# First inputs from two queues, contexts 3 and 4 and the later scratch fills asked for later, their rounding moved behind the first exponentials

## The chip, the cores and the metric

One Trainium2 chip, eight of its cores. Every core runs the same program on its own rows of the tokens (token `core + 8 i` of each sequence); no core talks to another. The metric is the device time of one execution, in microseconds (us), which is that of the slowest core. Every core has five engines with a queue of instructions each: PE (matmuls), DVE (vector), ACT (scalar functions), POOL (GpSimd) and SP, which only issues transfers. Engines wait for one another through semaphores only.

## The reference, cut to what matters

A block of two decoder layers on x of 4 x 512 x 256 in float32. The first half of the program, where the change lies, is a cross attention with relative positions over a context of the same size, 16 heads of 16:

```
qp = layernorm(x) @ Wq.T + bq;  kp = ctx @ Wk.T + bk;  vp = ctx @ Wv.T + bv
scores = (qp + r_w_bias) . kp * scale
pe     = pos_enc @ r_kernel                       # per head
rel    = (qp + r_r_bias) . pe * scale
scores = scores + rel_shift(rel) - causal * 1e7   # rel_shift skews each row by its own number
x      = x + tanh(g) * (softmax(scores) @ vp @ Wo.T + bo)
```

After it come a mixture of 8 experts (linear), a second cross attention over the same context with a mask on the keys, a small attention across the four sequences and a second mixture of experts (gelu).

## The kernel before

**Order of the work.** `schedule()` writes one list of steps, `STEPS`. Every engine walks through the same list and does its own part of each step, so the list sets the order on each queue, SP's and POOL's too. The prologue (the steps ahead of `attend`) loads the inputs, normalises x, forms the queries, the position terms and the first keys and values. `attend` then emits 32 units per attention (one unit is the core's 64 tokens of one sequence by two heads, 128 x 512 scores); a unit runs through `scores` (PE fills one of four banks, DVE adds the skewed term and takes the row's least, L1263), `exponentials` (ACT, L1044), `turn_p` (PE transposes, L799) and `weigh`. Keys and values of the later contexts are fillers between the units, `beside` puts further steps at given units.

**Contexts.** The four sequences' contexts are called 0 to 3 in the code (1 to 4 in the title). `load_context(b)` (L528) is one SP transfer of 512 KB. Step `split_context b` makes two parts of it: ACT rounds it into `ctx_high` (L1031), POOL subtracts into `ctx_low` (L676). `keys b` and `values b` on PE need both. Before the change the transfers of contexts 0, 1 and 2 are issued at the start, that of 3 in step `load_rest`; `split_context 2` and `3` are steps of the prologue, and 3 is its last step. ACT does its parts in the list's order: `split_context 3`, then the high part of `keys (1, 0)` (L976), then `exponentials 0`. DVE's part of `keys (1, 0)` (L1212) needs ACT's, and stands ahead of `scores 2` and `scores 3` on DVE; PE's `relative_group 4` needs the banks that those two release.

**The skew.** The relative term is made in groups of four units (`relative_group`, L722 and L729), copied from the banks by ACT and DVE into `rel` (L947), written by SP into a DRAM scratch row by row (L592, two transfers for each two units, called r = 0, 1, ...) and read back by POOL with a shifted row length (step `skewed r`, L660) into `skew`. Part of every scratch row has to hold a large negative number: `write_negs` (L537) fills eight scratch tensors from `negs`, four at the start and four in `load_rest`. SP waits ahead of the write of r = 0 for the first four fills, and ahead of r = 4 for all eight (L586).

**First inputs.** SP issues, in this order: x, const, wq, r_kernel (`rk`), positions (`pos`), wk, context 0, wv, context 1, bv, four fills, context 2. ACT issues only the four small `biases` transfers (L955, 1 KB each). ACT's first steps are: `wq_pairs` (L967, needs wq), `xT` (L984), `wk_high` (L1025, needs wk), `rel_query` (L1003, needs DVE's `query_f`). DVE's: the norm of x, then two additions on `biases` (L1183), then `rk_pairs` (L1195, needs rk), then `query_f` (L1235, needs PE's queries), all in that order. PE's `queries` (L760) need `wq_pairs` and `xT`; its `positions` (L739) need `rk_pairs` and `pos`. POOL makes `wk_low` (L671) once `wk_high` is there.

Of the kernel before, what the change touches and what calls it, by code (L numbers as in the profile page):

```python
# [43 lines left out]
ROWS = 2  # L44
# [31 lines left out]
def chunked(w):  # L76
    return w.rearrange("(c p) n -> p c n", p=P)
# [3 lines left out]
def schedule():  # L81
    def both(kind, n):
        return [(kind, n, half) for half in range(2)]
# [8 lines left out]
    s += [("query_parts", 1, 1), ("query_rest", 1, 1), ("load_rest",), ("skewed", 0), ("skewed", 1), ("split_context", 1)]  # L92
    s += both("keys", 0) + relative_group(2) + [("skewed", 2), ("skewed", 3), ("split_context", 2)] + both("values", 0) + relative_group(3)
    s += [("split_context", 3)]
# [14 lines left out]
    beside[MASK_AT] += [("mask",)]  # L109
    beside[FIRST_BLOCK[1]] += [("load_late",)]  # L110
# [28 lines left out]
FIRST_BLOCK_AT = [0, 1, 1, 2, 3, 4, 5, 6, 7, 8, 8, 9, 10]  # L139
MASK_AT = SLOTS * (B - 1) + 4  # L140
# [127 lines left out]
def program(nc, io, out):  # L268
# [5 lines left out]
    with stack:  # L274
# [142 lines left out]
        negs_set, negs_written, skew_set = sem("negs_set"), sem("negs_written"), sem("skew_set")  # L417
# [101 lines left out]
        def _(sp):  # L519
# [4 lines left out]
            sp.dma_start(rk[:, :, :], chunked(io["r_kernel"])).then_inc(rk_loaded, 16)  # L524
            sp.dma_start(pos[:, :, :], chunked(io["pos_T"])).then_inc(pos_loaded, 16)
# [11 lines left out]
            def write_negs(sets):  # L537
                for i in sets:
                    sp.dma_start(shifted_rows(i, L, TAIL), bcast(negs[:, :], [[0, ROWS], [1, TAIL]])).then_inc(negs_written, 16)
# [3 lines left out]
            load_context(2)  # L543
# [5 lines left out]
            for step in STEPS:  # L549
                kind = step[0]  # L550
                if kind == "load_rest":
                    write_negs(range(SETS, DRAM_SETS))
                    load_context(3)
                    sp.dma_start(bo[:, :], io["L0_bo"]).then_inc(bo_loaded, 16)
# [25 lines left out]
                elif kind == "relative" and step[1] % ROWS == ROWS - 1:  # L580
# [4 lines left out]
                    if r % DRAM_SETS % SETS == 0:  # L585
                        sp.wait_ge(negs_written, 16 * min(r + SETS, DRAM_SETS))  # L586
# [35 lines left out]
        def _(pool):  # L622
# [11 lines left out]
            for step in STEPS:  # L634
# [15 lines left out]
                elif kind == "skewed":  # L650

                    r = step[1]
                    pool.wait_ge(rel_written[r % SETS], 16 * SPANS * (r // SETS + 1))
# [297 lines left out]
        def _(act):  # L951
            for p in range(PAIRS):
                own = io["const"]
                rows = bass.AP(own.tensor, own.offset + p * C_ALL + C_BQ, [[PAIRS * C_ALL, ROW], [1, BIASES]])
                act.dma_start(biases[quarter(p), :], rows).then_inc(biases_loaded, 16)  # L955
# [511 lines left out]
```

## Time and profile before

| | us |
|---|---|
| median of 3 runs | 347.14 (347.08 to 347.88) |
| the profiled execution | 347.31 |
| its slowest core's span (core 5) | 345.3 |
| spans of the eight cores | 325.3 to 345.3 |
| PE busy on core 5 | 290.6 (84%) |
| DVE, ACT, POOL busy | 203.9, 159.7, 72.1 |
| chain that ended last, by engine | PE 54%, DVE 22%, issue 8%, DMA 6%, ACT 4%, SP's queue 3% |

The time of an execution is that of its slowest core plus what lies around the span, here 347.31 less 345.3, about 2.0 us. In the rows, "idle before <- X" in brackets is the time that the engine stood still before an instruction and what ended it. PEclk is the clock that TensorE was granted, as a share of full speed.

### The profile page before, as it was taken

The page shows a single profiled execution, that of the slowest core. Times are in us where ns is not written, and L with a number is a line of the kernel's source. Part 1 is how long each engine was busy: PE and PEld are TensorE (multiplying, and loading weights), DVE is VectorE, ACT ScalarE, POOL GpSimd, SP SyncE. Part 2 cuts the span into 40 slices and gives each one's busy share as a digit, 9 for nine tenths or more (in the row PEclk, how much of TensorE's full clock was granted, in tenths as well). Part 3 has the DMA queues.
Part 4 walks back from the last instruction along what each step waited for, and adds up shares of the span by engine and source line. Part 5 has one row for each costly group of instructions (what it writes and reads, how often), then busy time and mean ns, then how long its engine had stood idle before and what let it go on. Part 6 is the DMA issues. An engine that isn't in the chain of part 4 may idle for free.

```text
span 345.3 us, 5699 instructions; the slowest of 8 cores (325.3 to 345.3 us)
## 1 busy us (share of the span) xinstructions
PE 290.6 (84%) x1996; PEld 219.9 (64%) x1996; DVE 203.9 (59%) x497; ACT 159.7 (46%) x319; POOL 72.1 (21%) x82
## 2 busy tenths in 40 slices
PE   7878749989997978996699779878878897879996
PEld 6456437857675756684477658756645355668995
DVE  2586235663634353746637575588683789898433
ACT  3545053534543314332346543476851685956431
POOL 3525451120142011003300000001000473542000
PEclk9958667866676866887599998899995799989999
DMA  6979995589276603300000500799400000000000
GB/s 171 292 202 204 228 229 153 158 215 282 79 182 132 206 0 93 121 0 3 0 2 1 161 31 2 217 313 286 161 2 1 2 0 0 1 2 0 17 0 15
DMA packets 26123, 35.95 MB, mean 104 GB/s; under 512 B 2800, under 2 KB 18800, under 8 KB 25968
## 3 DMA queue, kind: packets, MB, share of 16 engines
q1 hardware_dynamic: 23856, 29.30, 30.3%
q0 software_dynamic: 2048, 6.29, 8.2%
q8 instruction: 16, 0.26, 0.3%
q14 instruction: 11, 0.09, 0.1%
q10 hardware_dynamic: 192, 0.00, 0.0%
HBM read 27.01 MB, written 8.59 MB: 103 GB/s over the span
## 4 chain that ended last, share of the span: by engine, by line
PE 54%; DVE 22%; issue 8%; DMA 6%; ACT 4%; SPq 3%; POOL 1%; DVEq 0%; ACTq 0%; POOLq 0%
PE bank L784 7%; PE bank L771 7%; PE bank L799 7%; PE bank L792 6%; PE bank L908 5%; PE bank L722 5%; DMA ctx<-in_ctx_T 4%; PE bank L887 4%; PE bank L815 3%; PE bank L850 3%; DMA wk<-in_L_WkT 2%; DVE xn L1172 2%; DVE w_low L1372 2%; DVE probs L1263 2%; PE bank L893 1%
## 5 line engine op out<-in xcount | busy, mean ns | idle before, releaser
L1044 ACT ACTIVATE probs<-probs,small 128x512 f32<-128x512 f32 x64 | 46.0, 718 | 13.8 <-DVE small L1263 13.7
L799 PE MATMUL bank<-const,probs 128*128 128x128 f32 (+2 forms) x256 | 47.8, 291 | 4.1 <-ACT turned_p L937 3.1
L799 PEld LDWEIGHTS bank<-const,probs 128*128 128x128 f32 (+2 forms) x256 | 33.3, 149 | 23.3 <-issue 14.1
L641 POOL TENSOR_SCALAR small<-small 128x1 f32<-128x1 f32 (+1 forms) x11 | 2.4, 223 | 155.2 <-DVE small L1159 155.2
L937 ACT ACTIVATE turned_p<-bank 128x512 f32<-128x512 f32 (+1 forms) x42 | 22.7, 544 | 18.3 <-PE bank L799 17.9
L660 POOL DMA_DIRECT2D skew<-scr_rel x32 | 19.0, 599 | 40.4 <-DVE small L1263 29.4
L1263 DVE CUSTOM_DVE_ANT_0 probs<-bank,skew 128x512 f32<-128x512 f32 x32 | 20.8, 687 | 9.5 <-PE bank L722 9.4
L722 PE MATMUL bank<-pos_parts,rel_query 32*128 32x512 f32 x96 | 15.9, 579 | 11.8 <-DVE small L1263 7.8
L686 POOL TENSOR_TENSOR w_low<-w,w_high 128x1024 fp32r<-128x1024 f32 x8 | 21.2, 2671 | 16.3 <-ACT w_high L1092 16.3
L1263 DVE CUSTOM_DVE_ANT_0 probs<-bank,mask_f 128x512 f32<-128x512 f32 x32 | 21.7, 689 | 4.7 <-PE bank L722 4.5
L792 PE MATMUL bank<-wo,wi 128*128 128x256 f32 x64 | 21.9, 503 | 2.2 <-DVE attended L1282 2.1
L722 PE MATMUL bank<-keys,query 32*128 32x512 f32 x192 | 19.7, 456 | 4.7 <-ACT rel L947 2.4
L784 PE MATMUL bank<-wv_high,ctx_high 128*128 128x256 f32 x64 | 21.5, 336 | 1.5 <-DVE attended L1282 1.5
L784 PE MATMUL bank<-wv_high,ctx_low 128*128 128x256 f32 x64 | 20.0, 313 | 0.0
L784 PE MATMUL bank<-wv_low,ctx_high 128*128 128x256 f32 x64 | 20.0, 313 | 0.0
L792 PEld LDWEIGHTS bank<-wo,wi 128*128 128x128 f32 x64 | 15.6, 253 | 6.1 <-issue 3.2
L722 PEld LDWEIGHTS bank<-pos_parts,rel_query 32*128 32x128 f32 x96 | 7.8, 251 | 17.3 <-DVE small L1263 9.9
L771 PE MATMUL bank<-ctx_high,wk_high 128*128 128x512 f32 x32 | 17.8, 556 | 0.8 <-DVE keys L1212 0.8
L1372 DVE TENSOR_TENSOR w_low<-w,w_high 128x1024 fp32r<-128x1024 f32 x8 | 16.1, 2031 | 1.9 <-ACT w_high L1093 1.3
L815 PE MATMUL bank<-turned_p,values 128*32 128x128 f32 (+2 forms) x512 | 16.7, 277 | 0.0
L784 PEld LDWEIGHTS bank<-wv_high,ctx_high 128*128 128x128 f32 x64 | 14.4, 225 | 3.6 <-DVE attended L1282 2.2
L1015 ACT ACTIVATE folded_high<-bank 128x512 fp32r<-128x512 f32 x8 | 4.8, 598 | 25.0 <-PE bank L792 25.0
(161 smaller groups left out, 678.5 us busy)
## 6 DMA issues: line engine op xcount, KB each, us to landing
w<-in_w SPq DMA_DIRECT2D x16, 512.0 KB, 10.2
scr_rel<-rel SPq DMA_DIRECT2D x16, 256.0 KB, 4.0
skew<-scr_rel POOLq DMA_DIRECT2D x16, 256.0 KB, 5.3
ctx<-in_ctx_T SPq DMA_DIRECT2D x4, 512.0 KB, 10.2
scr_rel<-rel SPq DMA_DIRECT2D x16, 128.0 KB, 3.3
skew<-scr_rel POOLq DMA_DIRECT2D x16, 128.0 KB, 4.3
wi<-in_L_WiT SPq DMA_DIRECT2D x8, 256.0 KB, 4.6
wo<-in_L_Wo SPq DMA_DIRECT2D x8, 256.0 KB, 5.9
```

The costliest lines, as they stand in the source:

```text
L660: pool.dma_start(skew[r % SETS][first:first + span, :, 0:SPAN * (t + 1)], rows).then_inc(skew_loaded[r % SETS], 16)
L686: pool.tensor_tensor(w1_low[:, e, :, :], w1[:, e, :, :], w1_high[:, e, :, :].bitcast(F32), ALU.subtract).then_inc(w1_split, 1)
L722: mm = pe.matmul(psum(unit_step)[:, :], left[quarter(p), half, lefts, columns], right[quarter(p), half, rights, :], start=(i == 0), stop=( ...
L771: mm = pe.matmul(to[:, :], w[:, c, half * P:(half + 1) * P], rows[:, c, b * L:(b + 1) * L], start=(c + i == 0), stop=(c == KC - 1 and i == ...
L784: mm = pe.matmul(to[:, k * D:(k + 1) * D], rows[:, c, at:at + P], w[:, c, :], start=(c + i == 0), stop=(c == KC - 1 and i == len(terms) - 1))
L792: mm = pe.matmul(to[:, half * D:(half + 1) * D], wi[e % 4][:, c, half * P:(half + 1) * P], wo[e % 4][:, c, :], start=(c == 0), stop=(c == ...
L799: mm = pe.transpose(to[:, at:at + size], probs[u % 6][first:P, k * P:(k + 1) * P], const[first:P, C_IDENT + first:C_IDENT + P])
L815: pe.matmul(to[rows, first:P], values[b][:, k, at:at + 2 * DH], turned_p[(PAIRS * g + p) % 6][:, start:start + size], start=(k == 0), stop ...
L937: ins = eng.tensor_copy(to, src) if on_vector(u) else eng.activation(to, src, ACT.Copy)
L1044: act.activation(probs[u % 6][:, :], probs[u % 6][:, :], ACT.Exp, bias=bias, scale=-1.0, accum_out=acc).then_inc(exp_done, 1)
L1263: dve.tensor_tensor_reduce(probs[u % 6][:, :], psum(step)[:, :], other, 1.0, MOST, ALU.add, ALU.min, to).then_inc(drains(step), 1)
L1372: dve.tensor_tensor(w2_low[:, e, :, :], w2[:, e, :, :], w2_high[e // 4][:, e % 4, :, :].bitcast(F32), ALU.subtract)\
```

## The change

Five things change, all in the order of issue; no instruction that computes is added or taken away.

- `rk` and `pos` are issued by ACT, ahead of its four `biases` transfers, and no longer by SP between wq and wk.
- Context 2 is issued by SP after the writes of r = 0 to 3 (step `load_context 2`), no longer at the start. Context 3 and `bo` are issued in a step beside unit 0, after the writes of r = 4 to 7.
- The second four scratch fills are issued in a step of their own after the writes of r = 4 and 5.
- `split_context 2` moves from the prologue to behind `keys (1, 0)` in unit 0, `split_context 3` from the end of the prologue to unit 6.
- The wait for the fills leaves SP's writes and goes to POOL's reads, ahead of `skewed 0` (first four) and `skewed 4` (second four), on two semaphores.

```diff
-    s += [("query_parts", 1, 1), ("query_rest", 1, 1), ("load_rest",), ("skewed", 0), ("skewed", 1), ("split_context", 1)]
-    s += both("keys", 0) + relative_group(2) + [("skewed", 2), ("skewed", 3), ("split_context", 2)] + both("values", 0) + relative_group(3)
-    s += [("split_context", 3)]
+    s += [("query_parts", 1, 1), ("query_rest", 1, 1), ("load_context", 2), ("skewed", 0), ("skewed", 1), ("split_context", 1)]
+    s += both("keys", 0) + relative_group(2) + [("skewed", 2), ("skewed", 3), ("write_negs",)] + both("values", 0) + relative_group(3)
...
+    beside[0] += [("load_context", 3), ("split_context", 2)]
+    beside[SPLIT_3_AT] += [("split_context", 3)]
...
+SPLIT_3_AT = 6
...
-        negs_set, negs_written, skew_set = sem("negs_set"), sem("negs_written"), sem("skew_set")
+        negs_set, negs_written, skew_set = sem("negs_set"), sems("negs_written", DRAM_SETS // SETS), sem("skew_set")
...
-            sp.dma_start(rk[:, :, :], chunked(io["r_kernel"])).then_inc(rk_loaded, 16)
-            sp.dma_start(pos[:, :, :], chunked(io["pos_T"])).then_inc(pos_loaded, 16)
...
-                    sp.dma_start(shifted_rows(i, L, TAIL), bcast(negs[:, :], [[0, ROWS], [1, TAIL]])).then_inc(negs_written, 16)
+                    sp.dma_start(shifted_rows(i, L, TAIL), bcast(negs[:, :], [[0, ROWS], [1, TAIL]])).then_inc(negs_written[i // SETS], 16)
...
             write_negs(range(SETS))
-            load_context(2)
...
-                if kind == "load_rest":
+                if kind == "load_context":
+                    load_context(step[1])
+                    if step[1] == B - 1:
+                        sp.dma_start(bo[:, :], io["L0_bo"]).then_inc(bo_loaded, 16)
+                elif kind == "write_negs":
                     write_negs(range(SETS, DRAM_SETS))
-                    load_context(3)
-                    sp.dma_start(bo[:, :], io["L0_bo"]).then_inc(bo_loaded, 16)
...
-                    if r % DRAM_SETS % SETS == 0:
-                        sp.wait_ge(negs_written, 16 * min(r + SETS, DRAM_SETS))
...
                     r = step[1]
+                    if r % SETS == 0 and r < DRAM_SETS:
+                        pool.wait_ge(negs_written[r // SETS], 16 * SETS)
                     pool.wait_ge(rel_written[r % SETS], 16 * SPANS * (r // SETS + 1))
...
         def _(act):
+            act.dma_start(rk[:, :, :], chunked(io["r_kernel"])).then_inc(rk_loaded, 16)
+            act.dma_start(pos[:, :, :], chunked(io["pos_T"])).then_inc(pos_loaded, 16)
             for p in range(PAIRS):
```

## Rows read from the trace of the kernel before

**Rows 1.** Spans and granted TensorE clock, three of the eight cores

```profile
core 4: 344.4 us, clock 0.827
core 5: 345.3 us, clock 0.831
core 6: 325.3 us, clock 0.927
```

**Rows 2.** Chain of waits of core 5: start us, us, what

```profile
30.69 13.98 DMA ctx<-in_ctx_T
```

**Rows 3.** Timeline of ACT, core 5: start us, us, what, idle before

```profile
44.70 1.06 ACT L1031 ACTIVATE ctx_high<-ctx 128x1024 fp32r<-128x1024 f32 x1 [9.04 <-DMA ctx<-in_ctx_T]
```

**Rows 4.** Timeline of PE, core 5

```profile
35.70 1.36 PE L722 MATMUL bank<-keys,query 32*128 32x512 f32 x10 [1.53 <-ACT rel L947]
...
47.78 2.25 PE L722 MATMUL bank<-pos_parts,rel_query 32*128 32x512 f32 x10 [5.77 <-DVE small L1263]
```

**Rows 5.** Timeline of PE, core 4

```profile
46.95 2.25 PE L722 MATMUL bank<-pos_parts,rel_query 32*128 32x512 f32 x10 [6.94 <-DVE small L1263]
```

**Rows 6.** Transfers of ctx: time from issue to landing

```profile
DMA to landing us min/median/max: 8.8/10.2/14.0
```

**Rows 7.** Timeline of SP's queue, core 5

```profile
27.00 3.64 SPq L539 DMA_DIRECT2D scr_rel<-negs  x4
30.69 0.65 SPq L529 DMA_DIRECT2D ctx<-in_ctx_T  x1
...
41.59 26.59 SPq L592 DMA_DIRECT2D scr_rel<-rel  x16
```

**Rows 8.** Waits of SP's queue, core 5: us in total, times, longest

```profile
SPq L586 <- DMA scr_rel<-negs: 9.7, 1, 9.7
```

**Rows 9.** Busy time by stretch, core 5: PE, PEld, DVE, ACT, POOL, PEclk, DMA

```profile
46.80:53.40 6.60, 5.62 (x29) 4.56 (x29) 3.36 (x8) 3.30 (x9) 3.66 (x5) 0.50 0.91 216
...
173.50:175.50 2.00, 2.00 (x16) 1.72 (x14) 0.00 (x0) 0.44 (x1) 0.00 (x0) 0.81 0.00 0
177.00:206.00 29.00, 24.54 (x245) 19.02 (x243) 19.42 (x63) 17.24 (x42) 0.80 (x2) 1.00 0.20 58
```

**Rows 10.** Timeline of ACT, core 5, its start

```profile
7.00 1.14 ACT L967 ACTIVATE wq_pairs<-wq 128x512 f32<-128x512 f32 x1 [2.01 <-DMA wq<-in_L_WqT]
...
11.54 1.14 ACT L1025 ACTIVATE wk_high<-wk 128x512 fp32r<-128x512 f32 x1 [2.93 <-DMA wk<-in_L_WkT]
12.57 0.63 ACT L1003 ACTIVATE rel_query<-query_f 128x512 fp32r<-128x512 f32 x1
...
21.65 0.63 ACT L1003 ACTIVATE query<-query_f 128x512 fp32r<-128x512 f32 x1 [3.10 <-DVE query_f L1235]
```

**Rows 11.** Timeline of DVE, core 5

```profile
7.84 0.23 DVE L1183 TENSOR_TENSOR small<-biases 128x2 f32<-128x2 f32 x2 [0.49 <-DMA biases<-in_const]
9.01 0.62 DVE L1195 COPY rk_pairs<-rk 128x512 f32<-128x512 f32 x1 [0.94 <-DMA rk<-in_r_kernel]
11.00 1.00 DVE L1235 TENSOR_SCALAR query_f<-bank,small 128x256 f32<-128x256 f32 x2 [1.36 <-PE bank L760]
13.23 1.69 DVE L1243 TENSOR_TENSOR rel_query<-query_f,rel_query 128x512 fp32r<-128x512 f32 x1 [1.24 <-ACT rel_query L1003]
...
22.32 0.69 DVE L1243 TENSOR_TENSOR query<-query_f,query 128x512 fp32r<-128x512 f32 x1 [0.70 <-ACT query L1003]
```

**Rows 12.** Timeline of POOL, core 5

```profile
12.83 1.53 POOL L671 TENSOR_TENSOR wk_low<-wk,wk_high 128x512 fp32r<-128x512 f32 x1 [3.63 <-ACT wk_high L1025]
```

**Rows 13.** Timeline of ACT, core 0

```profile
10.13 1.13 ACT L1025 ACTIVATE wk_high<-wk 128x512 fp32r<-128x512 f32 x1 [1.54 <-DMA wk<-in_L_WkT]
...
19.71 0.63 ACT L1003 ACTIVATE query<-query_f 128x512 fp32r<-128x512 f32 x1 [2.59 <-DVE query_f L1235]
```

**Rows 14.** DMA issues of core 5's first 12 us: KB, us from issue to landing

```profile
pos<-in_pos_T SPq DMA_DIRECT2D x1, 512.0 KB, 7.6
```

**Rows 15.** Timeline of SP's queue, core 5, its start

```profile
2.71 0.47 SPq L525 DMA_DIRECT2D pos<-in_pos_T  x1
```

## The prediction

> **What bounds the kernel now.** I read the spans first. The slowest cores, 5 and 4, take 345.3 and 344.4 us at a mean clock of 0.83, core 6 takes 325.3 at 0.927 [rows 1]: the same program, so the two slow cores' lower clock is worth some 20 us, and the sum has to be made on them. Then the chain of waits. Through the first 48 us it is no engine's own work: its longest piece is the transfer of context 3, 13.98 us [rows 2]. ACT's timeline says whom that holds: ACT stands 9.04 us for it, until 44.70 [rows 3]. Behind ACT's rounding stand ACT's high part of keys (1, 0), DVE's low part of it, DVE's scores 2 and 3, and PE's relative_group 4, which needs their banks. PE therefore stands 5.77 us until 47.78 on core 5 [rows 4] and 6.94 on core 4 [rows 5]. Nobody needs context 3 there: PE's keys 3 is ten units away. The wait is one of order, and PE is the engine that runs nearly without a gap afterwards.
>
> Why the transfer is late: SP issues four fills at 27.00 and takes 3.64 us for them, then context 3 at 30.69, and it lands at 44.7, the slowest of the four contexts (8.8 to 14.0 us) [rows 6, 7]. A second wait of order is on SP: it stands 9.7 us for the fills ahead of the write of r = 4, which goes out at 41.59 [rows 7, 8].
>
> The stand costs twice. From 46.80 to 53.40 the granted clock on core 5 is 0.50 (1.2 GHz), behind a PE that had stood still; in 173.50 to 175.50 it is 0.81 and from 177.00 it is 1.00 (2.4 GHz) [rows 9].
>
> **The change part by part**, on core 5, with core 4 beside it.
>
> 1. *Context 3 no longer ahead of the exponentials.* ACT's order becomes keys (1, 0), split of context 2, exponentials 0. DVE gets keys (1, 0) as soon as PE has made it. PE's stand of 5.77 (core 4: 6.94) goes. Next late is DVE on scores 3: behind PE's keys (1, 0) stand one instruction of ACT and three of DVE in a row, some 2.7 us at the 0.69 of a 128x512 in [rows 11]. PE made both keys and two relative matmuls between 37.06 and 42.01 [rows 4], so keys (1, 1) covers about 2.2 of it; I add 0.5.
>
> 2. *The clock behind the stand.* From 47.78 to 53.40 are 5.6 us at 0.50. At 0.81 the same work takes 5.6 x 0.50 / 0.81 = 3.5, so 2.1 us go (I take the same for core 4). Bounds: 0, if PE's later gaps draw the low clock anyway, and 2.8 if it were 1.00.
>
> 3. *Context 2 asked for later.* It is issued behind the writes of r = 3, at about 27, where the fills stood. ACT reaches its split after keys (1, 0), at 38 to 39 (37.06, less part 5, plus 2.2 and ACT's part). It lands 8.8 us later at best, 14.0 at worst: 36 to 41 [rows 6]. The near row is 8.8 to 10.2, as no fill stands ahead of it: no wait, or under 1 us. At 14.0 ACT stands 3 us, but PE has keys (1, 1), relative_group 4 and half of values 1, some 6 us, before it needs exponentials 0, so the cost for PE is between 0 and 1. Its rounding (1.06 on ACT [rows 3]) is only moved; POOL's part is first needed by keys 2. I take 0.
>
> 4. *Context 3, bo and the fills later.* The fills are issued after the write of r = 5 (about 31 to 35), r = 6 and 7 after them, context 3 at about 38. Landing within 14 is 52; ACT's split in unit 6 comes at about 60: the write of r = 11, whose relative term is of that unit, ended before at 41.59 + 26.59 = 68.18 [rows 7], less the gain. The fills landed within 11 us of their last issue (41.59 less 30.64 [rows 7]), so at about 46; POOL waits for them ahead of skewed 4 and behind it are skewed 5 and the low part of context 3, first needed by scores 8 and keys 3 after 60. Cost 0. The cover is some 8 us; past it each us of lateness is PE's.
>
> 5. *The fills' wait leaves SP.* The write of r = 4 goes out 10 us earlier. Nobody waited for it. But r = 3's write loses the fills behind it: PE stood 1.53 us at 35.70 because ACT's copy of the relative term waited for r = 3's write [rows 4]. I take 1.5 (bounds 0 and 1.5). Core 4 has no such wait.
>
> 6. *First inputs from two queues.* Two effects of opposite sign. wk is asked for two issues earlier (2 x 0.5 us [rows 15]), and ACT stood 2.93 us for it [rows 10]. What an early wk is worth shows on core 0, where it was there at 10.13 instead of 11.54: POOL's wk_low no longer lies on DVE's rel_query, which took 1.69 us beside it and its like 0.69 alone [rows 11, 12], and ACT reached the first `query` at 19.71 instead of 21.65 [rows 10, 13]. So the gain is at most 1.9. Against it: wq and x now share the engines with rk and pos, and ACT stood 2.01 us for wq already [rows 10]; above all, biases lie behind 768 KB on ACT's queue. DVE waits for them ahead of rk_pairs and query_f, and did at 7.84 [rows 11]. On SP's queue rk and pos took from 7.00 (wq landed) to 2.71 + 7.6 = 10.3 (pos landed), 3.3 us [rows 10, 14, 15]. So biases land between 7.84 + 3.3 = 11.1 and, if the rings halve each other's rate, 7.84 + 6.6 = 14.4. I take 12: bias additions 0.2, rk_pairs 0.6, query_f 1.0 end at about 14.0 instead of 12.0. ACT's rel_query then starts at 14.0 instead of 12.57, DVE's takes 0.7 instead of 1.69: net loss about 0.5. Bounds: a gain of 1.9, and at 14.4 a loss of 2.9.
>
> The Trainium skill ("DMA: Bandwidth & Descriptors", Rules for kernel authors) says that spreading transfers over SP, ACT and GpSimd does not raise the bandwidth, since they share 16 engines, and only saves issue time. By that rule part 6 has 1.0 us of earlier wk at best and the late biases in full. The same page (Queues, rings and completion order) says that each DMA engine takes one packet of a queue in turn, so four small transfers behind a long one each wait a turn; both rules lean to the upper bound.
>
> 7. *The clock's change at 176.* Work that lay up to 8 us behind that point is now done ahead of it, at 0.81 instead of 1.00, if the point stays where it is: 24.54 of 29.00 us were busy [rows 9], so 8 x 0.19 x 0.85 = 1.3 (bounds 0 and 1.5).
>
> **Sum.** Core 5: -5.8 + 0.5 - 2.1 - 1.5 + 0.5 + 1.3 = -7.1, to 338.2. Core 4: -6.9 + 0.5 - 2.1 + 0.5 + 1.3 = -6.7, to 337.7. Core 5 stays the slowest. The profiled execution took 347.31, 2.0 over its span, and lies 0.17 over the median shown: 338.2 + 2.0 - 0.2 = 340.0.
>
> **The rivals.**
>
> - *Biases late* (12 in 100). The upper end of part 6: biases at 14.4 or later, with wq late as well. DVE's wait on them is there already [rows 11], which speaks for it. Against: 3.3 us between them and the sum's case. 2.3 us more, and the chain may not win it back: 342.5 to 344.
> - *The wait only changes its name* (8 in 100). Context 2 or the fills land later than any row shows, because the writes of r = 4 to 7 and the fills now run beside it; ACT stands ahead of exponentials 0 or POOL ahead of skewed 4. Against: the covers of parts 3 and 4. It gives back 3 to 6 us: 343 to 346.
> - *More than forecast* (10 in 100). Part 6 gains 1.9, nothing is lost to parts 1 and 7: 338.2 - 2.4 - 0.5 - 1.3 = 334.0, so 335.8 in time; if the cores kept 1.00 throughout, core 6's 325 shows the floor.
> - *Slower by the clock* (4 in 100). PE's gap goes, PE's activity rises, and the 0.81 stretch of cores 4 and 5 does not end at 176 us but runs on. Its place is 177.00 onwards, where 24.54 of 29.00 us are busy [rows 9]. Price: cores 5 and 6 differ by 20.0 us [rows 1], put to the 160 us or so of the stretch, 0.125 us for each. It turns the gain of 7.1 over once the stretch runs some 57 us further; to the end of the kernel, with PE gating half of what is left, it costs 10: 350. Against: in the rows the stretch already holds through PE's stand and its end follows none of PE's waits that the change touches.
> - *No change* (3 in 100). The gain is all taken back by parts 3, 4 and 6 at their worst together: 346 to 348.
>
> The Trainium skill ("TensorE: Matmul & The Clock Gate", Part 1) puts a level of 13/16 of the full clock down to a current limit of the die, held while dense matmuls on several cores last. By that rule, the trace agrees on the level (0.81), and a busier PE can only lengthen the stretch: the rival above.
>
> **How the numbers follow.** My forecast has 63 in 100. Its own range: part 6 from -1.9 to +2.9, part 5 from 0 to -1.5, part 2 from 0 to -2.8, part 7 from 0 to 1.5; taken together not all at one end, 336 to 343.5. With the neighbours, so that no more than 2 in 10 is left out: 335.5 to 344.3. A measurement of this kernel tells 0.3% from no change, 1.04 us. Faster than 346.1 are the forecast, the first three rivals and no part of the last two: 0.93; within 0.3%, 0.03; slower, 0.04.
>
> **What would show it.** Right: on core 4 and 5 no wait of ACT for ctx over 1 us ahead of the first exponential, and PE's wait of 5.77 and 6.94 us ahead of its ten relative matmuls under 1 us; granted clock above 0.50 in the 6 us behind them; L586's wait gone from SP's list. DVE's wait on biases ends at 11 to 14; the first exponential starts near 40, where before ACT stood until 44.70. Wrong: DVE's wait on biases ending past 15, wq_pairs past 9, a wait of POOL for scr_rel<-negs followed by PE waiting for scores 8, a clock of 0.81 past 180 us, or a span of core 4 and 5 that fell by less than 3 us.

## The result, and the profile after

The changed kernel took 330.83 us (330.28 to 332.03, 4 runs), the kernel before 347.11 beside it (345.15 to 347.88, 4 runs): a ratio of 0.9525, interval 0.9475 to 0.9575, so 16.3 us less, where 7.1 had been forecast. Whether a core falls to a granted clock of 0.81 (the level of [rows 9]) differs by chip and by execution, it comes to neighbouring cores (0 and 1, 2 and 3, ...) together, and most of the gain here is that it no longer comes in the first half of the kernel.

The spans and mean granted clocks of the changed kernel, to be read against [rows 1]:

```profile
core 1: 328.2 us, clock 0.912
...
core 4: 327.2 us, clock 0.911
core 5: 322.6 us, clock 0.915
core 6: 320.4 us, clock 0.931
```

Cores 4 and 5 were 19 to 20 us over core 6 and at 0.83; now all eight lie between 320.4 and 328.2 at 0.911 to 0.931. The first thing to see is that the slow cores are gone, not that each core is faster.

**Where on the span.** The first exponential (ACT's first `probs<-probs,small`) is the landmark behind all that the change moved:

| core | 0 | 1 | 2 | 3 | 4 | 5 | 6 | 7 |
|---|---|---|---|---|---|---|---|---|
| first exponential before | 45.92 | 45.00 | 44.91 | 43.49 | 45.40 | 46.23 | 44.85 | 43.46 |
| after | 39.40 | 41.97 | 38.33 | 40.13 | 42.20 | 38.05 | 38.25 | 42.36 |
| span before | 327.9 | 331.9 | 339.7 | 340.0 | 344.4 | 345.3 | 325.3 | 329.0 |
| span after | 324.8 | 328.2 | 322.1 | 324.9 | 327.2 | 322.6 | 320.4 | 327.3 |
| gained up to the landmark | 6.5 | 3.0 | 6.6 | 3.4 | 3.2 | 8.2 | 6.6 | 1.1 |
| gained behind it | -3.4 | 0.7 | 11.0 | 11.7 | 14.0 | 14.5 | -1.7 | 0.6 |

Up to the landmark all cores gain, 4.8 us on average. Behind it cores 0, 1, 6 and 7, which had no 0.81 before, gain nothing (-1.0 on average); cores 2 to 5, which had it from 14 to 16 us up to 175 or 176, gain 12.8. Cores 0 and 6 even lose behind the landmark, and PE's clock has a part in it: between 177 and 206 us the mean granted clock of both was 1.00 and is 0.88 (core 0, before and after, columns as in [rows 9]):

```profile
177.00:206.00 29.00, 23.33 (x203) 18.61 (x204) 20.38 (x66) 13.23 (x32) 1.59 (x4) 1.00 0.36 108
```

```profile
177.00:206.00 29.00, 23.75 (x192) 19.20 (x192) 18.84 (x62) 12.66 (x32) 0.80 (x2) 0.88 0.41 125
```

PE's first matmul of the second attention's queries splits this once more, before and after, on core 5:

```profile
171.54 1.88 PE L760 MATMUL bank<-xT,wq_pairs 128*128 128x128 f32 x8
```

```profile
150.25 1.16 PE L761 MATMUL bank<-xT,wq_pairs 128*128 128x128 f32 x8
```

From the first exponential to there core 5 took 125.3 us before (171.54 - 46.23) and takes 112.2 after; from there to the end 173.8 and 172.35. So core 5's 22.7 us are 8.2 + 13.1 + 1.4. Core 6 took 112.05 for the middle part already before. The stretch by windows on core 5, before and then after (columns as in [rows 9]):

```profile
24.00:173.50 149.50, 126.36 (x807) 95.29 (x807) 76.05 (x185) 55.31 (x119) 35.73 (x42) 0.72 0.54 135
```

```profile
24.00:173.50 149.50, 129.49 (x999) 99.13 (x999) 87.94 (x222) 67.33 (x148) 36.76 (x44) 0.91 0.53 143
```

PE is busy for about as long (126.4 and 129.5 us) but gets through 999 matmuls instead of 807 in it: the granted clock is 0.91 instead of 0.72.

**The stand of PE is gone.** PE of core 5 at the place of [rows 4], and ACT's rounding of contexts 2 and 3 beside [rows 3]:

```profile
33.29 1.60 PE L723 MATMUL bank<-keys,query 32*128 32x512 f32 x12 [0.86 <-ACT rel L948]
...
38.65 1.56 PE L723 MATMUL bank<-pos_parts,rel_query 32*128 32x512 f32 x10 [0.38 <-DVE small L1266]
```

```profile
37.10 1.05 ACT L1034 ACTIVATE ctx_high<-ctx 128x1024 fp32r<-128x1024 f32 x1
38.05 0.71 ACT L1047 ACTIVATE probs<-probs,small 128x512 f32<-128x512 f32 x1
...
52.50 1.05 ACT L1034 ACTIVATE ctx_high<-ctx 128x1024 fp32r<-128x1024 f32 x1
```

Neither rounding has a bracket, so ACT waits for no context; PE's ten relative matmuls wait 0.38 us instead of 5.77, and start at 38.65 instead of 47.78. The clock behind them is 1.00 where it was 0.50:

```profile
41.00:47.00 6.00, 6.00 (x48) 4.81 (x46) 3.78 (x9) 2.97 (x8) 1.40 (x3) 1.00 1.07 280
46.80:53.40 6.60, 6.48 (x49) 4.79 (x46) 4.67 (x11) 4.55 (x9) 1.15 (x2) 1.00 0.91 223
```

SP's queue and POOL's wait for the fills, core 5, beside [rows 7, 8]:

```profile
26.79 0.63 SPq L529 DMA_DIRECT2D ctx<-in_ctx_T  x1
29.74 2.61 SPq L591 DMA_DIRECT2D scr_rel<-rel  x4
32.39 3.34 SPq L539 DMA_DIRECT2D scr_rel<-negs  x4
35.83 3.31 SPq L591 DMA_DIRECT2D scr_rel<-rel  x4
39.18 1.78 SPq L529 DMA_DIRECT2D ctx<-in_ctx_T  x1
```

```profile
45.60 2.34 POOL L661 DMA_DIRECT2D skew<-scr_rel  x4 [5.00 <-DMA scr_rel<-negs]
```

SP no longer waits; POOL does, 5.0 us, ahead of `skewed 4`. Nobody feels it: PE's next wait of any size is 1.28 us at 60.83.

**The start is later on seven of eight cores.** The first `query` on ACT was at 19.71 to 21.83 (mean 20.9) and is at 21.56 to 25.72 (mean 23.4). Core 1, the slowest now, shows how (DVE, then ACT):

```profile
7.14 0.43 DVE L1161 BATCH_NORM_STATS2 small<-x 128x6 f32<-128x256 f32 x1 [7.14 <-DMA x<-in_x]
...
11.94 0.23 DVE L1186 TENSOR_TENSOR small<-biases 128x2 f32<-128x2 f32 x2 [1.58 <-DMA biases<-in_const]
12.09 0.62 DVE L1198 COPY rk_pairs<-rk 128x512 f32<-128x512 f32 x1
16.75 0.99 DVE L1238 TENSOR_SCALAR query_f<-bank,small 128x256 f32<-128x256 f32 x2 [4.03 <-PE bank L761]
```

```profile
1.79 4.20 ACTq L958 DMA_DIRECT2D biases<-in_const  x4
6.02 1.28 ACT L963 ACT_TABLE_LOAD   x1 [6.02 <-issue]
...
11.05 1.12 ACT L970 ACTIVATE wq_pairs<-wq 128x512 f32<-128x512 f32 x1 [2.22 <-DMA wq<-in_L_WqT]
...
25.72 0.63 ACT L1006 ACTIVATE query<-query_f 128x512 fp32r<-128x512 f32 x1 [2.92 <-DVE query_f L1238]
```

On this core x landed at 4.70, biases were added at 8.12, `wq_pairs` stood at 7.73 and `query_f` at 11.57 before. With a second queue beside it, x itself lands 2.4 us later here, and everything with it. Two sets of cores are to be seen: x at 4.1 to 4.5 (cores 0, 2, 5, 6) and at 6.2 to 7.1 (1, 3, 4, 7), where before it was there at 3.5 to 4.7 on all eight. The late ones are exactly one of each pair of neighbours. The profiles of e2, e5, e12, f1 and f4 below, which have `rk` and `pos` ahead of the biases on ACT's queue too, show the same, though not always the same one of the two.

### The profile page after: what moved, and what is told of

Its sections match the earlier page's. It is cut to its first block, busy times and chain, and to the rows that moved or that the text cites. A ratio compares the mean times of both kernels' runs of the same rounds, so it can differ in the third digit from the quotient of the medians.

```text
span 328.2 us, 5698 instructions; the slowest of 8 cores (320.4 to 328.2 us)
## 1 busy us (share of the span) xinstructions
PE 272.7 (83%) x1996; PEld 206.8 (63%) x1996; DVE 202.1 (62%) x497; ACT 158.9 (48%) x319; POOL 72.5 (22%) x82
## 4 chain that ended last, share of the span: by engine, by line
PE 53%; DVE 25%; issue 10%; ACT 5%; DMA 4%; POOL 2%; SPq 1%; DVEq 0%; ACTq 0%; POOLq 0%
PE bank L772 7%; PE bank L785 7%; PE bank L800 6%; PE bank L909 5%; PE bank L793 5%; PE bank L723 4%; PE bank L888 4%; DVE probs L1266 3%; PE bank L816 3%; DVE xn L1175 3%; PE bank L851 3%; DMA scr_rel<-rel 2%; DMA x<-in_x 2%; PE bank L761 2%; PE bank L894 2%
## 5 line engine op out<-in xcount | busy, mean ns | idle before, releaser
L1047 ACT ACTIVATE probs<-probs,small 128x512 f32<-128x512 f32 x64 | 45.8, 716 | 13.3 <-DVE small L1266 13.2
L800 PE MATMUL bank<-const,probs 128*128 128x128 f32 (+2 forms) x256 | 45.5, 281 | 4.0 <-ACT turned_p L938 3.1
L938 ACT ACTIVATE turned_p<-bank 128x512 f32<-128x512 f32 (+1 forms) x42 | 22.7, 542 | 14.3 <-PE bank L800 14.3
L661 POOL DMA_DIRECT2D skew<-scr_rel x32 | 19.1, 600 | 23.9 <-DVE small L1266 11.7
L785 PE MATMUL bank<-wv_high,ctx_high 128*128 128x256 f32 x64 | 19.9, 311 | 3.1 <-DVE attended L1285 2.1
L751 PE MATMUL bank<-const,xn 128*128 128x128 f32 x20 | 5.2, 362 | 19.4 <-DVE xn L1175 19.3
L772 PE MATMUL bank<-ctx_high,wk_high 128*128 128x512 f32 x32 | 16.4, 513 | 3.6 <-issue 2.8
L793 PE MATMUL bank<-wo,wi 128*128 128x256 f32 x64 | 17.2, 415 | 2.3 <-DVE attended L1285 2.2
L785 PE MATMUL bank<-wv_high,ctx_low 128*128 128x256 f32 x64 | 18.6, 291 | 0.0
L723 PE MATMUL bank<-pos_parts,rel_query 32*128 32x512 f32 x96 | 12.8, 456 | 5.9 <-DVE pos_parts L1215 2.7
L751 PEld LDWEIGHTS bank<-const,xn 128*128 128x128 f32 x20 | 2.6, 175 | 21.8 <-DVE xn L1175 17.7
L785 PEld LDWEIGHTS bank<-wv_high,ctx_high 128*128 128x128 f32 x64 | 12.7, 199 | 5.0 <-DVE attended L1285 2.8
L793 PEld LDWEIGHTS bank<-wo,wi 128*128 128x128 f32 x64 | 12.4, 203 | 4.9 <-issue 3.2
## 6 DMA issues: line engine op xcount, KB each, us to landing
w<-in_w SPq DMA_DIRECT2D x16, 512.0 KB, 10.8
```

The lines of the kernel that those rows point to most:

```text
L661: pool.dma_start(skew[r % SETS][first:first + span, :, 0:SPAN * (t + 1)], rows).then_inc(skew_loaded[r % SETS], 16)
L723: mm = pe.matmul(psum(unit_step)[:, :], left[quarter(p), half, lefts, columns], right[quarter(p), half, rights, :], start=(i == 0), stop=( ...
L772: mm = pe.matmul(to[:, :], w[:, c, half * P:(half + 1) * P], rows[:, c, b * L:(b + 1) * L], start=(c + i == 0), stop=(c == KC - 1 and i == ...
L785: mm = pe.matmul(to[:, k * D:(k + 1) * D], rows[:, c, at:at + P], w[:, c, :], start=(c + i == 0), stop=(c == KC - 1 and i == len(terms) - 1))
L793: mm = pe.matmul(to[:, half * D:(half + 1) * D], wi[e % 4][:, c, half * P:(half + 1) * P], wo[e % 4][:, c, :], start=(c == 0), stop=(c == ...
L800: mm = pe.transpose(to[:, at:at + size], probs[u % 6][first:P, k * P:(k + 1) * P], const[first:P, C_IDENT + first:C_IDENT + P])
```

## The experiments

The theory after the result: two effects. (a) The order part (contexts, fills, waits) removes PE's stand. (b) The queue part (`rk` and `pos` on ACT) makes the start later, but keeps away the 0.81. The rival: the order part does both. Behind it, a question: what draws the 0.81, and is it PE's early work?

The share of "pairs" below is counted over timed executions: of four pairs of neighbouring cores in each, those with a mean granted clock of at most 0.862 over the whole execution. "Clear" means executions in which no pair was under 0.89.

**1. Each part alone, and a third way.** All beside the kernel before on one chip: 345.24 there (342.37 to 352.6), 18 of 28 pairs.

```diff
 e1_order_only: after, but
+            sp.dma_start(rk...) ; sp.dma_start(pos...)      (SP, between wq and wk)
-            act.dma_start(rk...) ; act.dma_start(pos...)
 e2_queue_only: before, with exactly this moved the other way
 e3_biases_first: after, with rk and pos behind the four biases on ACT
 e4_split3_only: before, but
-    s += [("split_context", 3)]
+    beside[6] += [("split_context", 3)]
```

> The changed kernel with rk and pos back on SP, between wq and wk; the new order of contexts, fills and splits stays. Theory A (the clock): the 0.81 stretch of cores 2 to 5 is gone from the changed kernel because the two-queue start makes the cores begin their first matmuls late and at different times. Then this kernel keeps the old start, the 0.81 stretch is there again on four cores, from about 14 to 176 us, and it takes 337 to 341 us. Theory B: PE's stand at 42 to 47 us, or the order around it, is what brings the 0.81. Then no core shows 0.81 and, with the first matmuls 1 to 4 us earlier than in the changed kernel, it takes 325 to 330. In both: PE's stand ahead of its ten relative matmuls under 1 us.

Measured: 338.81 (337.52 to 342.11), ratio 0.9822 (0.9717 to 0.9926), 14 of 20 pairs. PE's stand is gone on all cores, first `query` at 20.2 to 22.4. The 0.81 is on all eight cores of its profile. The order part alone is thus worth 6.4 us here, with the 0.81 still there.

> The kernel before with only rk and pos moved to ACT's queue ahead of biases. Theory A: no 0.81 on any core; the stand for context 3 stays (5 to 8 us of PE), the start is 1 to 5 us later, so 333 to 338 us. Theory B: the 0.81 stretch stays, the start costs 1 to 5 us: 348 to 352.

Measured: 336.65 (335.12 to 337.33), ratio 0.9765 (0.9679 to 0.9852), 0 of 16 pairs. PE's stand is as before:

```profile
45.39 2.26 PE L720 MATMUL bank<-pos_parts,rel_query 32*128 32x512 f32 x10 [7.15 <-DVE small L1263]
```

The first exponential comes at 43.1 to 48.6 us (mean 45.9), where the kernel before had it at 43.5 to 46.2 (44.9). So the part whose early effect is a loss gives 8.6 us, and what it gains is clock. This is what told the two effects apart. Yet the 0.81 is not gone from the whole kernel: cores 2 and 3, the slowest of this profile (335.3 and 334.8 us), have it from about 272 us to their end; core 2 is shown, then core 0, which doesn't:

```profile
273.00:334.00 61.00, 56.24 (x308) 49.34 (x306) 38.42 (x66) 30.10 (x45) 10.96 (x7) 0.81 0.01 3
```

```profile
273.00:328.00 55.00, 49.09 (x302) 42.99 (x300) 36.59 (x64) 29.03 (x44) 10.67 (x6) 0.97 0.01 4
```

> The changed kernel with ACT's four small transfers of biases ahead of rk and pos. If late biases are what holds DVE at the start (1.6 to 3.1 us of wait in the changed kernel), that wait falls under 1 us and the first query comes 1 to 3 us earlier, with the total lower by as much, unless x and wq (which ended later in the changed kernel too) hold the chain: then the total stays within 1 us. Theory A of the clock allows the 0.81 stretch to come back if the start is as early and as even as before: 337 to 341 then; theory B does not.

Measured: 333.16 (331.91 to 333.68), ratio 0.9665 (0.9583 to 0.9747), 0 of 16 pairs. x, biases and wq are early again, but `pos` is now the late one, on core 1 of its profile (PE):

```profile
15.14 6.56 PE L740 MATMUL bank<-pos,rk_pairs 128*128 128x512 f32 x8 [4.30 <-DMA pos<-in_pos_T]
```

The first `query` comes at 23.2 us on average, against 23.4 in the changed kernel. So the four small transfers ahead of the long ones save next to nothing at the start: one input or the other is late. That it is so because the same bytes have to come was not tested.

> The kernel before with one step moved: the split of context 3 from the end of the prologue to unit 6. Its transfer and all others stay. Theory of the stand: ACT no longer stands 9 us ahead of the first exponential, and PE's stand of 5 to 8 us is gone. Theory A: 0.81 stretch as before, 338 to 341 us. Theory B: no 0.81, 325 to 330. Rival: the fills' wait on SP (9.7 us) takes its place, as the writes of r = 4 to 7 hold the rel buffers: PE stands over 3 us for ACT's or DVE's relative copies of units 16 to 19, and 342 to 347.

Measured: 344.24 (342.3 to 346.99), ratio 0.996 (0.9801 to 1.0119), 9 of 16 pairs. The one moved step removes the stand on most cores (core 5, PE):

```profile
37.06 1.56 PE L722 MATMUL bank<-pos_parts,rel_query 32*128 32x512 f32 x10 [0.38 <-DVE small L1263]
```

and the time shows no difference all the same (338 to 341 had been expected). The cores that fall to 0.81 decide it: the slowest of its profile, 6 and 7 (342.0 and 340.8 us), have it from 15.5 to 175 us and again from 278 us to their end. Taken alone it would have read as "context 3 didn't matter".

**2. The changed kernel again, warm-ups, a late pos.** On a chip where the kernel before kept its clock: 335.47 (14 runs), 3 of 56 pairs. The warm-ups are PE's 20 matmuls on `negs`: 14 before the first data are there (L693), 6 just ahead of the queries (L698).

```diff
 e5_after_again: none
 e6_order_no_warm: e1, and e7_before_no_warm: before, both with
-WARM_UPS = 7
-MORE_WARM_UPS = 3
+WARM_UPS = 0
+MORE_WARM_UPS = 0
 e8_order_late_pos: e1, with pos issued by SP behind wk and context 0
```

> The changed kernel itself, unaltered, as the yardstick beside the next three on the same chip. If the missing 0.81 stretch belongs to the kernel and not to the chip or the day: no core at 0.81 before 180 us, 330 to 333 us, ratio 0.95 to 0.965. If it was chance: 0.81 on some cores and 335 to 341.

Measured: 331.43 (330.2 to 339.56), ratio 0.9893 (0.9856 to 0.9931). The expected ratio of 0.95 to 0.965 was missed. Where the clock holds, the whole change is worth 1.1%, about 4 us: the 331 is the same as ever, only the kernel before is at 335.5 instead of 347.

> The changed order with rk and pos on SP (as in the run with the order alone, 338.8 us, 0.81 on all cores), and without the 20 matmuls that only keep TensorE busy ahead of the first transposes and queries; the output is the same. Theory D (dense early work): the 0.81 is drawn by how dense PE's first 15 us are, so without those matmuls the stretch is missing and the time is 326 to 333. Theory S (spread): it is drawn by the eight cores doing their queries and positions at one time; that evenness stays, so does the 0.81 on four or more cores, 337 to 342. In both the first queries and positions run at 0.50 and cost 1 to 3 us.

Measured: 329.09 (328.54 to 329.89), ratio 0.9822 (0.9795 to 0.9849): 2.3 us under the changed kernel on the same chip. The first exponential comes at 37.5 to 40.1 (mean 39.2), in e5 at 38.9 to 44.4 (mean 41.2): the later start of the queue part, seen at the landmark. The order part, here without warm-ups, gives 6.4 us against the kernel before.

> The kernel before without the same 20 matmuls, output the same. Theory D: no 0.81 before 180 us, the stand for context 3 stays, 332 to 338. Theory S: 0.81 as before on four cores, 345 to 349.

Measured: 336.31, ratio 1.0045 (1.0021 to 1.0069). The warm-ups give the kernel before 0.45%, and no more.

> The changed order with all first inputs on SP, and pos issued behind wk instead of ahead of it, so that on every core alike the positions' matmuls start some 1 to 2 us later, apart from the queries'. Theory S: the cores stay even, 0.81 stays on four or more, 338 to 341. Theory D: the gap between queries and positions thins the early work, no 0.81, 327 to 331, which would beat the changed kernel.

Measured: 335.26, in single runs 328.54, 329.05, 335.26, 336.57 and 340.98: clear twice, one pair at the lower clock three times (3 of 20). No ratio came of it. A late `pos` alone doesn't keep the 0.81 away: the kernel before had 3 of 56 on this chip.

**3. Again on a chip that falls.** The kernel before: 346.99 (337.0 to 350.55, 9 runs), 24 of 36 pairs.

```diff
 e9_order_again: e1 unchanged;  e10_order_no_warm_again: e6 unchanged
 e11_rk_behind_biases: e1, but
-            sp.dma_start(rk...)
+            act.dma_start(rk...)                            (ACT, behind the biases)
 e12_after_no_warm: after, with WARM_UPS = MORE_WARM_UPS = 0
```

> The changed kernel with rk and pos back on SP, once more. Where no core is granted 0.81, the earlier start (first query near 20.5 us instead of 21.6 to 25.7) makes it 2 to 3 us faster than the changed kernel: 328 to 329 us, 0.98 of the kernel before. Where cores are at 0.81: 337 to 340. Rival: the queue part of the change is a gain by itself, then this kernel is slower than 331 with no 0.81 on any core.

Measured: 338.65 (335.05 to 341.56), 10 of 20 pairs; in the profiled execution cores 4 and 5:

```profile
core 4: 329.6 us, clock 0.853
core 5: 332.9 us, clock 0.853
```

> The same order without the 20 matmuls that keep TensorE busy at the start, output the same. If those matmuls help to draw the 0.81, this kernel shows it in clearly fewer of its runs than the kernel with them beside it on the same chip, and takes 328.5 to 330. If they do not: as often as the one beside it, and then 337 to 342.

Measured: 329.95 (326.92 to 333.14), ratio 0.9514 (0.9423 to 0.9604), 0 of 20 pairs.

> The changed order with pos on SP and only rk on ACT, behind the four small transfers. If biases behind pos and pos behind rk are what cost the changed kernel its start, x is there at 4 us, biases at 8, and the first query at 20 to 21: 327.5 to 329.5 without 0.81. If half of the traffic on ACT's queue is enough to keep the 0.81 away, none of its runs is over 332; if the evenness of the cores draws it, 336 to 341 where the order-only kernel has it too.

Measured: 331.47 (329.65 to 343.37), ratio 0.9577 (0.9508 to 0.9645), 1 of 28 pairs. One 256 KB transfer on the other queue is enough to go from about half of the pairs to almost none, while the start stays early (first `query` 20.4 to 21.9). In five of its seven executions one pair or another was still at a mean of 0.88 to 0.89, between the two levels of this count. That is the mean of the cores that have only the late stretch in the profiles of e2, e4, e9 and f1 (0.877 to 0.896); e11's own profile has none.

> The changed kernel without the same 20 matmuls, output the same. The start is late for the data's sake, so little is lost: 330 to 332, no 0.81. If the matmuls matter for the clock of the queries there, 1 to 3 us more than the changed kernel's 331.

Measured: 333.21 (330.14 to 335.17), ratio 0.9588 (0.9495 to 0.9681), 0 of 20 pairs.

By then "PE's early work draws it" looked well, as e6, e10 and e12 had no early 0.81. The next experiment was made to break it.

**4. The early work put back, and taken away.** The kernel before: 346.87 (344.65 to 347.96, 11 runs), 39 of 44 pairs.

```diff
 f1_after_more_warm: after, with
+WARM_UPS = 10
+MORE_WARM_UPS = 6
 f2_before_no_warm_again: e7 unchanged;  f3_order_no_warm_third: e6 unchanged;  f4_after_third: after unchanged
```

> The changed kernel with 32 warm-up matmuls instead of 20 (WARM_UPS 10, MORE_WARM_UPS 6), so that PE is busy in the first 16 us as it was before the change (changed kernel: 10.9 to 13.3 of 16 us; kernel before: 12.9 to 14.1). Theory 'early work draws the 0.81': on a chip where the kernel before falls to 0.81, this one does too on some pairs of cores, and takes 336 to 342 against 330 to 333 of the changed kernel. Theory 'later order of issue, or the shared queues, keep it away': no 0.81 ahead of 200 us, 331 to 334. On a chip where the kernel before keeps 1.00 both give 331 to 334.

Measured: 332.48 (330.46 to 333.64), ratio 0.9576 (0.953 to 0.9623), 0 of 24 pairs. PE is as busy at the start as in the kernel before: 13.5 of the first 16 us on average over the cores (12.2 to 14.9), against 13.3 (12.9 to 14.1). Between 8 and 16 us cores 1, 2 and 7 are above any core of the kernel before (7.4 to 8.0 against at most 7.2), cores 0, 3 and 6 below (5.8 to 6.0 against at least 6.6). Core 7:

```profile
8.00:16.00 8.00, 8.00 (x34) 5.70 (x32) 3.00 (x7) 4.50 (x6) 2.83 (x4) 1.00 0.99 333
```

With the work put back and the 0.81 still away, the amount of PE's early work isn't what decides. In the profile cores 2 and 3 again have the late stretch, from about 265 us.

> The kernel before without its 20 warm-up matmuls. Theory 'early work draws the 0.81': on a chip where the kernel before falls to 0.81 (342 to 350 us), this one does not and takes 335.5 to 338, with PE's stand of 3 to 7 us ahead of relative_group 4 still there. Theory 'the order behind 30 us draws it' (PE standing, then in full work): 0.81 as in the kernel before, 342 to 350.

Measured: 340.36 (336.11 to 354.39), 5 of 28 pairs: 336.1 and 336.6 where clear (for these the ratio is 0.9697, 0.9633 to 0.976), 336.7 and 340.4 with a pair at 0.88, 348 to 354 with one or two pairs at the lower clock.

> Order part alone without warm-ups: 327 to 331 on any chip, no 0.81 ahead of 200 us, and 1 to 4 us under the changed kernel run beside it. The other theory (the queue part is worth its own gain even without 0.81): level with the changed kernel or over it.

Measured: 335.0 (328.38 to 347.76), 4 of 28 pairs; 328.4, 330.2 and 331.3 where clear, and for these the ratio is 0.9513 (0.9452 to 0.9574). So without warm-ups the 0.81 is rarer, not gone: e10 had been luck in part.

> The changed kernel unchanged, as the measure for the other three on this chip: 330 to 333, without 0.81 ahead of 200 us on most executions.

Measured: 333.29 (329.77 to 334.86), ratio 0.957 (0.9507 to 0.9634), 0 of 24 pairs.

**5. Two last tries at the cause.** On the chip of the first group. The kernel before: 347.02 (343.74 to 349.54, 11 runs), 35 of 44 pairs.

```diff
 g1_order_pool_late: e1, but POOL, ahead of wk_low
+                    elif i == 0:
+                        pool.wait_ge(query_low_ready, 1)
 g2_order_gap: e1, with
+MORE_WARM_UPS = 0
```

> Order part alone, with POOL's wk_low held back until DVE's first rel_query is made, so that fewer engines are at work together between 12 and 16 us. In that stretch DVE, ACT and POOL were busy 8.8 to 9.3 us together in the kernels that fell to 0.81 (before, e1, e4, e9) and 5.7 or less in the changed kernel. Theory 'engines at work together': the sum falls to about 7, and on a chip where the kernel before falls to 0.81 this one does so rarely: 328 to 332. Theory 'it is not that': a pair of cores at a mean clock under 0.862 in about half of the cases, as in e1 and e9, 335 to 342. On a chip where the kernel before keeps 1.00 it tells nothing.

Measured: 340.8 (338.02 to 346.34), ratio 0.9791 (0.9674 to 0.9908), 18 of 28 pairs. Core 0 of its profile, at 0.81 from 15.8 us:

```profile
12.00:16.00 4.00, 3.27 (x22) 1.45 (x20) 2.24 (x4) 3.24 (x6) 2.41 (x2) 0.99 1.05 351
```

DVE, ACT and POOL together are busy 7.9 us there, not the 7 expected, and 7.7 to 9.3 over the eight cores, where e1 has 8.1 to 9.0. The edit hardly changed what it was meant to change, so it doesn't test the theory. In the profiles of the kernels with `rk` and `pos` on ACT's queue the same sum is 2.6 to 7.1, which fits it. Against it speaks e8, with 0.9 to 5.9 and 3 of 20 pairs at the lower clock on a chip where the kernel before had 3 of 56. It stays open.

> Order part alone, without the 6 warm-up matmuls between turn_x and queries, so that PE stands some 1 to 2 us at 8 us, with the 14 first ones as they were. Theory 'PE without a gap ahead of 15 us draws it': no 0.81 on a chip where the kernel before falls to it, 328 to 332. Theory 'it is not that': 335 to 342, as e1 and e9 gave. On a chip where the kernel before keeps 1.00 it tells nothing.

Measured: 338.34 (332.23 to 340.86), ratio 0.9639 (0.9487 to 0.979), 6 of 24 pairs. Rarer, as without warm-ups, and not gone.

**Taken together**, in the four groups of runs in which the kernel before fell (three chips, the first and the fifth group on the same one):

| kernels | pairs at 0.862 or less |
|---|---|
| all first inputs on SP, warm-ups as they were (before, e1, e4, e9, g1) | 167 of 236 |
| all on SP, fewer or no warm-ups (e10, f2, f3, g2) | 15 of 100 |
| only `rk` on ACT (e11) | 1 of 28 |
| `rk` and `pos` on ACT, warm-ups as they were, more or none (e2, e3, e12, f1, f4) | 0 of 100 |

The count takes the mean of a whole execution and doesn't say when a core was at 0.81. The profiles show two stretches. The early one begins at 14 to 16 us on most cores and lasts 158 to 162 us on every core that has it, the same length on both of a pair. In e1, cores 0 and 1 fell only at about 31 us and were still at 0.81 when those of the kernel before were back at 1.00 (core 0):

```profile
184.00:190.00 6.00, 5.40 (x50) 4.12 (x52) 4.05 (x14) 3.86 (x10) 0.00 (x0) 0.81 0.28 88
```

The late stretch begins at 265 to 278 us and lasts to the end of the kernel or near it. It is there with the queue part (e2, f1) and without it (e4, e9, g1).

That the queue part keeps the early stretch away is shown, with the order part (e3 against e1 on one chip, e11 and e12 against e9 on another) and without it (e2). It doesn't keep the late one away. How it acts on the early one stays open. Not by PE's amount of work in the first 16 us (f1); not by a late `pos` (e8). The engines at work together weren't really tested (g1). The late x on one core of each pair is a likeness to the 0.81, which comes by pairs as well; but e3 and e11 have x at 3.6 to 4.5 us on all cores and hardly fell. That the cores start less evenly (first `query` within 2.1 us before, 4.2 after) doesn't fit either: e11's lie within 1.5 us, as e9's do. No experiment set the two cores of a pair off against one another and changed nothing else.

## Why the prediction was wrong

It was 340.0 with a range of 335.5 to 344.3; 330.83 lies 4.7 under the range. The step that failed is the one on which all others stand: "the sum has to be made on them", the two cores at 0.83, with the clock's stretch of 0.81 taken as given and only its end discussed (part 7). The rival "more than forecast" named the floor, "if the cores kept 1.00 throughout, core 6's 325", and had 10 in 100; its last clause is near what came (slowest span 328.2). Its own condition, a gain of 1.9 in part 6, did not come, and its 335.8 us lie 5 over the measurement.

- **Part 1, the stand:** right. 5.77 became 0.38 on core 5 (forecast 0.5), and no wait is left there on core 4.
- **Part 2, the clock behind it:** the 0.50 is gone there, and the clock is 1.00 instead of the 0.81 assumed. The same work, from the ten relative matmuls to the second half of `values`, took core 5 from 47.78 to 53.73 us, 5.95, and takes from 38.65 to 42.38, 3.73 (before, then after). That is 2.2 less, and 2.1 had been forecast:

```profile
53.73 0.42 PE L784 MATMUL bank<-wv_high,ctx_high 128*128 128x256 f32 x1
```

```profile
42.38 0.39 PE L785 MATMUL bank<-wv_high,ctx_high 128*128 128x256 f32 x1
```

But on the cores without 0.81 such a gain isn't kept. The mean granted clock of cores 0, 6 and 7 stayed where it was (0.922 and 0.916, 0.927 and 0.931, 0.912 and 0.911), and behind the landmark they gained -3.4, -1.7 and 0.6 us. The part's lower bound of 0 had named this (later gaps that draw the low clock anyway); which gaps do it here stays open.
- **Part 3, context 2:** right. Issued at 26.79, split at 37.10 (forecast 38 to 39), no wait.
- **Part 4, context 3 and the fills:** cost 0 was right. Context 3 was issued at 39.18 and split at 52.50, not at 60. POOL's wait of 5.0 us for the fills was not in the sum; its cover held.
- **Part 5, SP's wait:** gone, as said. The gain of 1.5 from r = 3's write came in full. PE of core 5 had two waits for ACT's copy there, this one and the 1.53 of [rows 4]:

```profile
33.58 0.59 PE L722 MATMUL bank<-keys,query 32*128 32x512 f32 x2 [0.86 <-ACT rel L947]
```

The 1.53 is gone, and the 0.86 at 33.29 that is left is the first one.
- **Part 6, two queues:** mis-sized. Taken as a loss of 0.5; the first `query` came 2.5 us later on average, and 3.7 to 4.7 later on cores 1, 4 and 7. Biases were added at 10.8 to 13.5, about the 12 forecast; what was missed is x itself, first in SP's queue and 2.4 us later on core 1. Core 5, on which the sum was made, is the one core that lost nothing (21.65 to 21.56). ACT's issue of the biases took 2.1 to 4.6 us instead of 1.94, which had been no term at all. The Trainium skill ("DMA: Bandwidth & Descriptors", Rules for kernel authors) says that another issuing queue adds no bandwidth; this trace agrees: between 8 and 16 us the eight cores moved 317 GB/s each on average before, and 317 after.
- **Part 7, the change at 176:** forecast as a loss of 1.3; there was no 0.81 to leave. Its place took a gain of 13.1 us on core 5 between the first exponential and the second attention's queries, of which 2.2 are part 2's.

On the cores without 0.81 before, the change gave 1.7 to 4.9 us of span, and on the chip of the second group it gave 4: less than the 7.1 forecast, by part 6, and because what is gained up to the first exponential isn't kept in full behind it. Without part 6 the sum has 7.6; the order part alone gave 6.4 (e1), and 8.3 between the medians of e9's chip, with the 0.81 still there. So the terms of order were about right, and what was wrong is the clock that they were put on. The rest, some 12 of the 16.3 us, is the clock.

The rival "slower by the clock" argued by the Trainium skill's "TensorE: Matmul & The Clock Gate", Part 1, that dense matmuls on several cores hold the level of 13/16, so that a busier PE could only lengthen it. The measurements decide otherwise here: f1's PE was as busy in its first 16 us as that of the kernel before (13.5 and 13.3 us), and 0 of 24 pairs had the level over the execution. In the kernel before the stretch ended at 175 to 176 us while dense work went on, and wherever it came early it ended 158 to 162 us after its start.

**The best version.** Where the clock held, the order part without warm-ups beat both: 329.09 against 331.43 and 335.47 on one chip. On two falling chips it gave 329.95 and 335.0, where the changed kernel gave 333.21 (without warm-ups) and 333.29. It is the faster in most clear executions (326.9 to 333.1 against 329.8 to 334.0) and the less steady one. The changed kernel is the steadier choice; e11, with 331.47 and only one pair in 28, lies between.

## What to carry to other kernels

When cores that run the same program differ by 20 us and by 0.1 in granted clock, forecast two sums, one on the slow cores and one on the undisturbed ones, and give the vanishing of the low clock a chance that moves the range; a change of the start may decide it. Judge a change by a landmark on every core, then the rest, because a single time mixes some 4 us from the work itself with 12 of clock (e4 removed the stand and measured as nothing). Look at when a core is at the low clock, and not only at its mean. And a transfer moved to a second queue is not earlier for free: here the first input on the other queue paid, on one core of each pair.

## What was not expected of the hardware

- The 0.81 comes by pairs of neighbouring cores and by chip: 3 of 56 pairs on one, 18 of 28 to 39 of 44 in four groups of runs on three others, for the same kernel.
- A change of the first inputs' queue decides over 160 us: in the kernel before the 0.81 began at 14 to 16 us and ended at 175 to 176 on four cores, two of each die, through waits and dense work alike. Its length was 158 to 162 us in every profile that has it, also where it began at about 31 us (e1, cores 0 and 1).
- A second stretch at 0.81 comes at 265 to 278 us in some profiles, with and without the queue part.
- Moving 256 KB of input to ACT's queue (e11) took the pairs at the lower clock from 10 of 20 to 1 of 28.
- The issue of four 1 KB transfers behind 768 KB on ACT's queue held ACT for 2.18 us on core 5 and 4.20 on core 1, and its table load with it (2.70 before, 4.0 and 6.0 after).
